# Mixture-of-experts stage: the row numbers of a unit's adding stores are written by VectorE in the middle of that unit's round instead of at the end of the round before

## The diff under test

The call of `set_y_at` for unit g+1 at the end of VectorE's slot g goes; VectorE's slot g writes `y_at` for unit g itself, behind the splits of the slot and behind `w_at`, and ahead of `hidden`. The call for the first routed unit ahead of the loop goes too. Nothing else changes; `set_y_at` and its wait are as before.

```diff
                     if (g + 4).exists and not (g + 4).first(SU + 3):
                         set_w_at(g + 4)
+                    if g.routed:
+                        set_y_at(g)
                     if (g + 1).exists:
                         hidden(g + 1)
                         hidden_rest(g + 1)
-                    if g.routed and (g + 1).exists:
-                        set_y_at(g + 1)
                     if not g.routed:
                         add(g)
...
                     set_x_at(Unit(0, SU + n))
-                set_y_at(Unit(0, SU))
                 x_rest(Unit(0, 0))
```

## The program it belongs to

```python
x = hidden_states.reshape(-1, H)                       # 2048 x 512
logits = x.astype(jnp.float32) @ gate_w.T
scores = jax.nn.sigmoid(logits)
_, topk_idx = lax.top_k(scores + expert_bias[None, :], TOP_K)
topk_w = jnp.take_along_axis(scores, topk_idx, axis=-1)
topk_w = topk_w / jnp.sum(topk_w, axis=-1, keepdims=True)
combine = jnp.zeros((T, E), dtype=x.dtype).at[jnp.arange(T)[:, None], topk_idx].set(topk_w)
def step(acc, ws):
    wg, wu, wd, cw = ws
    return (acc + cw[:, None] * (silu(x @ wg.T) * (x @ wu.T) @ wd.T), None)
routed, _ = lax.scan(step, jnp.zeros_like(x), (w_gate, w_up, w_down, combine.T))
shared = silu(x @ sw_gate.T) * (x @ sw_up.T) @ sw_down.T
return (routed + shared).reshape(orig_shape)
```

## Where the time went without the edit

| | us | share of the span |
|---|---|---|
| median of three runs | 1554.25 | |
| the profiled execution's own time | 1556.61 | |
| its span | 1554.8 | 100% |
| TensorE matmul busy | 1348.3 | 87% |
| VectorE busy | 951.3 | 61% |
| GpSimd busy | 717.9 | 46% |
| ScalarE busy | 637.8 | 41% |

### Profiler output for the unedited kernel

How to read it: one execution, slowest core, us unless ns; L and a number is a source line. 1 busy time by engine, 2 the same in 40 slices (tenths; PEclk the granted TensorE clock), 3 DMA queues, 4 the chain that set the end, 5 groups by cost and what they waited for, 6 DMA issues and landing times. The chain is left out here.

```text
span 1554.8 us, 23311 instructions
## 1 busy us (share of the span) xinstructions
PE 1348.3 (87%) x8240; PEld 1169.6 (75%) x8240; DVE 951.3 (61%) x1455; ACT 637.8 (41%) x990; POOL 717.9 (46%) x525
## 2 busy tenths in 40 slices
PE   5999999997499999999995226999999999999994
PEld 4888888886368778788784225899988888888883
DVE  5454444443256569899988868547655655566562
ACT  4222222122255355545551100426565556555652
POOL 1323333321444344345431000027888888888883
PEclk9999999999699999999996558999999999999997
DMA  5000000000123323324321030265688787777765
GB/s 220 15 15 13 13 13 0 13 0 1 49 85 129 99 95 109 122 99 139 104 94 41 27 132 0 68 217 145 122 195 191 151 203 146 152 156 160 155 134 72
DMA packets 59337, 151.36 MB, mean 97 GB/s; under 512 B 14514, under 2 KB 14770, under 8 KB 55844
## 3 DMA queue, kind: packets, MB, share of 16 engines
q0 software_dynamic: 34592, 80.59, 24.0%
q1 hardware_dynamic: 24692, 70.06, 13.2%
HBM read 160.23 MB, written 33.03 MB: 124 GB/s over the span
## 5 line engine op out<-in xcount | busy, mean ns | idle before, releaser
L2000 PE MATMUL m_g_ps<-m_xT_halves_sb,m_w_halves_sb 128*128 128x256 f32 x2640 | 334.9, 287 | 31.3 <-DVE m_w_halves_sb L1767 26.4
L2000 PEld LDWEIGHTS m_g_ps<-m_xT_halves_sb,m_w_halves_sb 128*128 128x128 f32 x2640 | 324.1, 194 | 40.6 <-issue 20.5
L1681 POOL DMA_INDIRECT out<-m_y_rows_sb,m_y_at_sb x94 | 185.7, 1975 | 44.4 <-issue 21.4
L1367 PE MATMUL k_g_ps<-cols_halves,k_w_halves_sb 128*128 128x512 f32 x768 | 184.7, 397 | 5.2 <-DVE k_hidden_halves_sb L1254 3.8
L1379 PE MATMUL k_d_ps<-k_w_halves_sb,k_hidden_halves_sb 128*128 128x512 f32 x768 | 185.7, 395 | 0.0
L1649 POOL DMA_INDIRECT m_x_rows_sb<-xn_rows,m_x_at_sb x94 | 106.9, 1137 | 152.9 <-PE m_x_ps L1985 114.9
L1367 PEld LDWEIGHTS k_g_ps<-cols_halves,k_w_halves_sb 128*128 128x128 f32 x768 | 145.6, 191 | 36.9 <-issue 4.9
L1379 PEld LDWEIGHTS k_d_ps<-k_w_halves_sb,k_hidden_halves_sb 128*128 128x128 f32 x768 | 142.9, 189 | 31.5 <-issue 2.9
L2016 PE MATMUL m_d_ps<-m_w_halves_sb,m_hidden_halves_sb 128*128 128x512 f32 x660 | 160.1, 392 | 0.0
L531 PE MATMUL proj_ps<-attn_w_halves_sb,hT_halves_sb 128*128 128x512 f32 x576 | 143.5, 403 | 1.6 <-DVE hT_halves_sb L371 1.6
L2016 PEld LDWEIGHTS m_d_ps<-m_w_halves_sb,m_hidden_halves_sb 128*128 128x128 f32 x660 | 120.5, 188 | 22.8
(11 more groups left out here) (232 smaller groups left out, 2267.4 us busy)
## 6 DMA issues: line engine op xcount, KB each, us to landing
k_w_raw_sb<-ffn_w SPq DMA_DIRECT2D x64, 512.0 KB, 3.6
xin_sb<-x SPq DMA_DIRECT2D x8, 512.0 KB, 3.4
k_x_sb<-x SPq DMA_DIRECT2D x8, 512.0 KB, 4.2
k_vT_sb<-ctx SPq DMA_DIRECT2D x8, 512.0 KB, 3.5
xn_rows<-k_xn_rows_of_batch_sb SPq DMA_DIRECT2D x8, 512.0 KB, 3.0
m_x_rows_sb<-xn_rows SPq DMA_DIRECT2D x8, 512.0 KB, 4.0
out<-acc SPq DMA_DIRECT2D x16, 256.0 KB, 4.3
scores_masked_sb_sb<-attn_w SPq DMA_DIRECT2D x3, 1024.0 KB, 6.3
```

What stands on the lines that cost most here:

```text
L1367: last = pe.matmul(gps[:, c, :], w1(par, x, k, c), cols[:, y, k, bass.ds(j * TB, TB)], start=(m == 0 and k == 0), stop=(m == 2 and k == KC ...
L1681: pool.indirect_dma_start(out, bass.IndirectOffsetOnAxis(y_at[:, g.par, h:h + 1], 0), y[:, g.par, h, :], None, compute_op=ALU.add)\
L2000: last = pe.matmul(gps[:, g.par, part, c, :], w1h[:, g.par, i, w:w + P], xh[:, g.par, j, k, :], start=(m == 0 and k == 0), stop=(m == 2 an ...
```

## Forecast, written ahead of the run

The prediction took GpSimd's issuing of indirect transfers to bound the routed stage, with TensorE next. From 1554.25 us it took 2.6 us for the tail and 0.7 us for less hindrance, giving about 1551 us, range 1534 to 1570.

## On the chip

The kernel now needs 1.6% more time.

The changed kernel takes 1582.69 us (median of 6 runs, 1573.98 to 1585.85), the kernel before 1554.36 us (6 runs, 1552.42 to 1563.17). The ratio is 1.0163, 95% interval 1.0131 to 1.0195: slower by about 25 us (0.0163 x 1554), between 20 and 30. The profiled execution of the changed kernel is its fastest one, 1573.98 us with a span of 1572.2 us, against a span of 1554.8 us before: 17.4 us of the loss stand in the two traces.

A forecast was written before the change was run, and what follows sets the result against it.

The forecast's parts named there:

- GpSimd is full and sets the pace, and the new order puts no wait on it: Routed stage: GpSimd's six transfers fill each 10.3 us round; the row numbers follow weight row numbers it already needs.
- Most of the freed 132 us of VectorE's wait goes nowhere: Routed stage: VectorE's 131.9 us store wait in 39 rounds goes, but GpSimd's six issues stay, so little is gained.
- A quicker GpSimd could gain 27 us at most: Routed stage: if GpSimd got quicker, TensorE's idle 6.8% of some 400 us bounds the gain at 27 us, 1527 us.
- TensorE runs ahead until ScalarE's results wait for the buffer of the stores: Routed stage: earlier splits may let TensorE run ahead until ScalarE's results wait for the store's buffer; no size given.
- The tail gains 2.6 us: Last four pairs of stores: with results ready earlier, all steps take 7.66 us, 15.32 in place of 17.90 us.
- VectorE's splits hinder GpSimd's issues a little less than before, by 0.7 us: Issues near the end: a little less hindrance, entered as 0.7 us off the time.
- the way to a slower kernel: Moved splits hold GpSimd's issues more often: half a microsecond more in 39 rounds, about 1571 us; slower given 0.33.
- better and worse meetings: Splits against GpSimd's issues: hits could become more common, or the new phase equally hit less often; both sides stay wide.

## Review

### Why the prediction was wrong

The main cause: the change took away a wait of VectorE that nobody needed for data at that moment but that set when VectorE's weight splits run. GpSimd, which issues the indirect transfers back to back with 0.3 us between them, sets the pace of the routed stage before and after. An issue that begins during a weight split is held until the split ends. Without the wait the splits fall on the weight and token gathers: GpSimd's issues took 420.0 us in place of 404.6 us, 15.4 of the 17.4 us by which the profiled spans differ. The rise is in the long split, of the first-layer weights (2.29 us): issues begun in it lost 59.2 us in place of 36.9 us. With the wait alone put back the kernel took 1559.36 us (ratio to before 1.0024, interval 0.9990 to 1.0058); with the long split cut into four instructions the changed kernel took 1528.1 us and the kernel before 1531.14 us, so the difference went with the holds.

Point by point:

- *GpSimd is full and sets the pace, and the new order puts no wait on it.* Right. In 100 us it is busy 82.4 us before and 82.9 us after, and the rest is its gaps; TensorE and VectorE, freed of one wait, took up new ones for GpSimd's gathers (34.5 and 67.4 us in 400 us).
- *Most of the freed 132 us of VectorE's wait goes nowhere.* Right as far as it went, but it was worth less than nothing: the wait had a use. *A quicker GpSimd could gain 27 us at most, down to 1527 us, since TensorE then sets the pace.* Nothing in the change made GpSimd quicker, but with the long split cut into quarters the changed kernel came to 1528.1 us (1518.03 in its fastest run), with TensorE busy all the time from 1200 to 1300 us.
- *TensorE runs ahead until ScalarE's results wait for the buffer of the stores.* Wrong. In the routed stage the engines came up against GpSimd's gathers first, VectorE where it rewrites the weight row numbers after the last weights have landed, and TensorE at the token rows.
- *The tail gains 2.6 us, since the last four pairs of stores then follow each other at the 7.66 us of the last step before.* The direction was right, the size was not: the four last pairs of stores came 1.2 us closer together (24.37 us in place of 25.56), since the steps, now 8.21, 8.30 and 7.86 us, did not come down to 7.66 us: that length is not fixed.
- *VectorE's splits hinder GpSimd's issues a little less than before, by 0.7 us.* This is the step that failed, and it decides the outcome. The holds (the time of the issues above the shortest of their kind) grew by 15.4 us between the two profiled executions. The prediction had seen the hold (in the kernel before, a store that began during a split took 3.70 us against 1.56) and named it as the way to a slower kernel, at half a microsecond a round and 1571 us; over 47 units the trace has 0.33 us a round (15.4 / 47). So the mechanism and nearly its size were there, but better and worse meetings were taken as equally likely, and the sum went by a small gain. It is not that hits became more common, as the prediction put it: 47 issues began in the long split before and after, but earlier in it, and the mean hold rose from 0.78 to 1.26 us. The timed runs lost 28 us in the median, above the range that ended at 1570.

Why the splits moved can be told from the traces. In the kernel before, VectorE waits behind the landing of the stores, so its splits follow GpSimd's own rhythm: 28 of the 94 stores begin within 0.01 us of the long split and lose 0.06 us in the mean, and 44 others begin inside it and lose 0.75 us in the mean. Free of the wait, the long split starts as soon as ScalarE has made the first half (ScalarE ends the 0.28 us of idle time ahead of it), and in the changed kernel that is in the middle of the weight gathers: 32 of the 94 begin in it and lose 42.5 us, 1.33 us in the mean, where in the kernel before none did.

The Trainium skill bears on this in "SBUF — State Buffer". By its section "Who interferes with whom" a VectorE instruction with two SBUF inputs contends with a GpSimd instruction that reads SBUF; by its section "Summary: rules for kernel authors" the second of the two to issue is blocked until the first finishes. For GpSimd behind VectorE the traces agree, on the issue of indirect transfers, which have their row numbers in SBUF: a gather of 1.01 us took 2.24 us when it began 0.92 us into a split of 2.29 us, and one that began before the split took 1.01; the split with a PSUM operand held nothing. For VectorE behind GpSimd they do not show it: of the changed kernel's 47 long splits from 1000 us on, 41 began inside an issue, and all 47 took 2.29 us. Whether it is the reading of the row numbers that is held, no run here separates.

What stays open: the timed runs lost 25 us (20 to 30) by the ratio, the traces show 17.4 and 21.9 us in two executions of the changed kernel, of which 15.4 and 17.5 us are issue time. The longer executions have the lower granted clock (1573.98 us at 0.942, 1581.87 to 1585.85 us at 0.935 to 0.937), and at like clock the loss is 21 to 22 us; the few microseconds beyond the issue time were not traced to a cause.

### What to carry to other kernels

Where GpSimd's indirect transfers set the pace, look at the length of each issue, not only at the engine's waits: here one that varied between 1.0 and 2.9 us for the same transfer was being held, and the timeline showed by what. A wait on another engine may be what keeps its long SBUF instructions out of the way, so before taking it out, lay the new start times of those instructions over the issues of one round. Cutting a long VectorE instruction with both operands in SBUF into a few short ones made this kernel less sensitive to that timing: it was worth 1.8% in the kernel before, more than the reordering cost.

### What the runs showed of the hardware that was not expected

- Between two VectorE instructions that follow each other without a wait, GpSimd gets in: with quarters of about 0.6 us a weight gather begun 0.92 us into them took 1.24 us and finished before the fourth quarter did.
- The hold goes one way in these traces: an issue that begins during a split with both operands in SBUF waits, a split that begins during an issue does not (41 of the changed kernel's 47 long splits from 1000 us on began inside an issue, and all 47 took 2.29 us).
- Which of the two starts first decides by a hair: in the kernel before, a store that began in the same 0.01 us as the long split (both at 1302.07) took 1.61 us, while one that began 0.07 us behind it (1508.55 against 1508.48) took 3.70.
